# Attention with routed experts: a table region per expert, a new split of the slot lists, weight copies ahead, three output banks

**Profiler page.** The page is one execution under the profiler, slowest core; times in us unless marked ns, Lnnn a source line. Parts: engine busy times, 40 slices in busy tenths (PEclk is TensorE's granted clock), DMA queues, the critical chain, the costliest instruction groups (busy, mean ns, idle before and its releaser), DMA issues.

```text
span 253.1 us, 4844 instructions
## 1 busy us (share of the span) xinstructions
PE 227.6 (90%) x1318; PEld 172.7 (68%) x1318; DVE 174.4 (69%) x664; ACT 131.9 (52%) x312; POOL 102.6 (41%) x166
## 2 busy tenths in 40 slices
PE   6989999999999999999999989999746589999950
PEld 5867666777677767767777657678545568888840
DVE  3376553968977877986876895857688667666640
ACT  2337577368358358557644454664403156666620
POOL 3870020120640550451340350173327678767670
PEclk9999999999999999999999999999976589999996
DMA  4999980010200120210020125421002273764100
GB/s 122 293 340 372 336 206 21 0 43 17 91 22 0 44 84 0 85 42 4 21 105 4 62 65 167 109 85 34 22 0 76 74 202 97 195 193 136 35 3 0
DMA packets 18838, 24.08 MB, mean 95 GB/s; under 512 B 4617, under 2 KB 14092, under 8 KB 18812
## 3 DMA queue, kind: packets, MB, share of 16 engines
q1 hardware_dynamic: 14747, 12.22, 17.7%
q0 software_dynamic: 4064, 11.56, 13.0%
HBM read 10.12 MB, written 12.01 MB: 87 GB/s over the span
## 4 chain that ended last, share of the span: by engine, by line
PE 77%; DVE 10%; DMA 4%; issue 2%; ACT 2%; SPq 1%; POOLq 0%; POOL 0%; DVEq 0%; ACTq 0%
PE ps_u L1027 21%; PE ps_s L1007 17%; PE ps_t L1016 10%; PE ps_s L1094 8%; PE ps_s L1086 7%; PE ps_m L1055 3%; PE ps_s L1079 2%; PE ps_m L1037 2%; PE ps_m L989 2%; PE ps_m L1049 1%; DMA block_in<-expert_rows 1%; DVE neg_max L527 1%; PE ps_s L997 1%; PE ps_m L982 1%; DMA wv_sb<-in_L_attn_Wv 1%
## 5 line engine op out<-in xcount | busy, mean ns | idle before, releaser
L1027 PE MATMUL ps_u<-probsT,values 128*128 128x512 f32 x128 | 65.8, 600 | 1.6 <-ACT probsT L864 1.6
L1007 PE MATMUL ps_s<-keysT,qT 128*128 128x512 f32 x192 | 54.2, 419 | 1.2 <-DVE keysT L518 0.6
L864 ACT COPY probsT<-ps_t 128x512 f32<-128x512 f32 x56 | 31.9, 588 | 37.5 <-PE ps_t L1016 37.4
L447 POOL DMA_INDIRECT expert_rows<-pay,position x32 | 32.3, 1008 | 42.6 <-DVE scan L662 34.0
L456 POOL DMA_INDIRECT out<-block_out,block_in x39 | 38.5, 988 | 24.9 <-DVE block_out L739 20.9
L856 ACT ACTIVATE probs<-ps_s,neg_max 128x1024 f32<-128x1024 f32 x32 | 35.8, 1118 | 21.8 <-DVE neg_max L527 21.6
L527 DVE TENSOR_REDUCE neg_max<-ps_s 128x1 f32<-128x1024 f32 x32 | 39.1, 1223 | 9.4 <-PE ps_s L1007 8.0
L1007 PEld LDWEIGHTS ps_s<-keysT,qT 128*128 128x128 f32 x192 | 34.9, 188 | 13.2 <-issue 4.4
L1016 PEld LDWEIGHTS ps_t<-ident,probs 128*128 128x128 f32 x256 | 30.6, 141 | 12.1 <-issue 6.3
L1016 PE MATMUL ps_t<-ident,probs 128*128 128x128 f32 x256 | 37.2, 273 | 0.0
L901 ACT ACTIVATE hiddenT<-ps_s,block_w 128x128 f32<-128x128 f32 x78 | 24.4, 364 | 17.1 <-PE ps_s L1086 17.0
(11 more groups left out here) (131 smaller groups left out, 292.4 us busy)
## 6 DMA issues: line engine op xcount, KB each, us to landing
block_in<-expert_rows SPq DMA_DIRECT2D x39, 130.0 KB, 2.3
expert_rows<-pad_rows POOLq DMA_DIRECT2D x1, 2600.0 KB, 20.2
expert_rows<-pad_rows POOLq DMA_DIRECT2D x1, 2470.0 KB
values<-xn SPq DMA_DIRECT2D x8, 256.0 KB, 2.3
w_sb<-in_L_ffn_w SPq DMA_DIRECT2D x1, 1024.0 KB, 19.5
w_sb<-in_L_ffn_w SPq DMA_DIRECT2D x2, 512.0 KB, 18.2
out<-block_out,block_in POOLq DMA_INDIRECT x39, 2.4
x_all<-in_L_attn_x SPq DMA_DIRECT2D x2, 256.0 KB, 2.9
```

Of the source, the lines that this page charges most:

```text
L447: pool.indirect_dma_start(out=table[:, :], out_offset=bass.IndirectOffsetOnAxis(ap=position[:, s, j:j + 1], axis=0), in_=pay[:, s, j, :], ...
L864: act.copy(probsT[:, c % 2, :], ps_t[c % 2][:, :]).then_inc(pT_copied[c % 2], 1)
L1007: last = pe.matmul(ps_s[j % 2][:, h * G:(h + 1) * G], qT[:, g % 2, qh, j * P:(j + 1) * P], keysT[:, kh, at:at + G], start=(n == 0), stop=( ...
L1027: pe.matmul(ps_u[:, :], values[:, c, :], probsT[:, c % 2, :], start=(c == 0), stop=(c == KC - 1)).then_inc(mixed, 1)
```

**Starting point.**

| what | value |
|---|---|
| time, median of 3 | 255.06 us (255.01 to 255.96) |
| profiled execution | 254.84 us, of which the recorded span is 253.1 us |
| PE, PEld (weight load) busy | 90%, 68% of the span |
| DVE (VectorE), ACT (ScalarE), POOL (GpSimd) busy | 69%, 52%, 41% |
| granted TensorE clock, mean | 0.964 of full speed |
| chain that ended last | PE 77%, DVE 10%, DMA 4%, issue 2%, ACT 2% |

**Computes.**

```python
x = x + attention(layernorm(x))          # q, k, v from 128x128 weights; softmax(q k^T) * 128**-0.5 @ v
z = layernorm(x)
scores = softmax(z @ w_router + b_router)
p, e = max(scores), argmax(scores)       # per token: a probability and one expert
h = relu(z @ w1[e] + b1[e])
x = x + (h @ w2[e] + b2[e]) * p
```

**Change tried.** The table gets a region of 4096 + 128 rows for each expert, so a row's place is its expert's region start plus a running count. Placement shrinks from 20 steps to 5. The table is not filled in advance. When all counts are known, SyncE (5 experts) and ScalarE (3) each write 128 padding rows behind the last row of a region. One more block of padding serves unused slots. The expert of a slot is no longer read from the loaded rows but from the list, which stays in SBUF, on one partition, where SyncE, TensorE and VectorE read it. The lists hold 13, 4 and 22 slots; the second is ordered a group earlier, the third after output 11. w1 copies have four buffers instead of two. From slot 6 on the down product alternates among three PSUM banks. VectorE's slot work is split in two (`weights_of`, `output_of`), and the interleaving of slots with the last two groups is rewritten.

```diff
-    ROW = 2 * D + 4
+    ROW = 2 * D + 2
+    REGION = B * N + P
-    RING = 16
+    RING, W1_RING = 16, 4
-    STAGES = ((GROUPS - 4, full(GROUPS - 4)), (GROUPS - 2, full(GROUPS - 2) - full(GROUPS - 4)),
-              (GROUPS - 1, BLOCKS - full(GROUPS - 2)))
+    STAGES = ((GROUPS - 4, full(GROUPS - 4)), (GROUPS - 3, full(GROUPS - 3) - full(GROUPS - 4)),
+              (GROUPS - 1, BLOCKS - full(GROUPS - 3)))
+    PADS_ON_SP = 5
...
-        ps_down = ps_s[1][:, G:G + D]
+        LATE = 6
+        def ps_down(d):
+            return (ps_s[1][:, G:G + D], ps_t[1][:, 0:D], ps_u[:, 0:D])[d % 3 if d >= LATE else 0]
+        def last_in_same_bank(d):
+            if d <= LATE:
+                return d - 1
+            return d - 3 if d - 3 >= LATE else None
...
+        def pad_region(eng, engine, e):
+            at = nc.values_load_multi_w_load_instructions(base_i[0:1, e:e + 1], engines=[engine], ...)[1][0]
+            eng.dma_start(table[bass.ds(at, P), :], pad_rows[:, :]).then_inc(pads_out, 16)
...
     # SyncE
-                sp.wait_ge(ordered, n + 1)
-                sp.dma_start(block_order[lo:hi, :], order_i[0:count, n:n + 1], ...)
-                sp.wait_ge(order_out[n], 16)
-                sp.dma_start(order_row[0:1, lo:hi], block_order[lo:hi, :].rearrange("n c -> c n"), ...)
-                sp.wait_ge(order_in[n], 16)
+                if r == LAST:
+                    sp.wait_ge(base_known, 1)
+                    for e in range(PADS_ON_SP):
+                        pad_region(sp, mybir.EngineType.SP, e)
+                    sp.wait_ge(pads_out, 16 * E)
+                    sp.wait_ge(unused_out, 16)
...
     # GpSimd
-            for n, (lo, hi) in enumerate(((0, BLOCKS // 2), (BLOCKS // 2, BLOCKS))):
-                pool.dma_start(table_columns[:, lo:hi, :],
-                             pad_rows[:, :].unsqueeze(1).to_broadcast([P, hi - lo, ROW])).then_inc(rows_out[n], 16)
+            pool.dma_start(table_blocks[UNUSED, :, :], pad_rows[:, :]).then_inc(unused_out, 16)
...
             scale_x1(LAST - 1)
-            scatter_outputs(0, 5)
+            scatter_outputs(0, 2)
             number_rows(LAST - 1)
+            scatter_outputs(2, 3)
+            scatter_rows(LAST - 1)
+            scatter_outputs(3, 4)
             scale_x1(LAST)
-            scatter_outputs(5, 6)
-            scatter_rows(LAST - 1)
-            scatter_outputs(6, 7)
             number_rows(LAST)
+            scatter_outputs(4, 8)
             scatter_rows(LAST)
-            scatter_outputs(7, BLOCKS)
+            scatter_outputs(8, BLOCKS)
...
     # VectorE
+            def weights_of(a):
+                expert_at[a] = expert_of(dve, mybir.EngineType.DVE, a)
+                wait(dve, b_relu, a - W1_RING + 1)
+                dve.tensor_copy(block_w1[a % W1_RING], w1_sb[:, bass.ds(expert_at[a], 1), :]...).then_inc(b_w1, 1)
...
+                for n in range(len(STAGES) - 1):
+                    if r == STAGES[n][0]:
+                        note_base(r)
+                        order_blocks(n)
+                if g == LAST:
+                    dve.wait_ge(experts_in, 16 * (2 + 2 * HC))
+                    for a in range(W1_RING):
+                        weights_of(a)
...
+            choose(LAST)
+            output_of(7)
+            weights_of(12)
+            probability(LAST)
+            place_rows(LAST)
+            tell_base()
+            output_of(8)
...
+            output_of(11)
+            weights_of(16)
             order_blocks(2)
+            for a in range(12, LAST_LIST):
+                output_of(a)
+            weights_of(LAST_LIST)
+            weights_of(LAST_LIST + 1)
+            for a in range(LAST_LIST + 2, BLOCKS):
+                weights_of(a)
+                output_of(a - 2)
...
     # TensorE; rows_in, up and down are the three parts of the slot
             moe(6)
             attend(LAST)
-            count(LAST - 1)
             moe(7)
+            moe(8)
+            moe(9)
             transpose_xn2(LAST)
+            moe(10)
             router(LAST)
-            moe(8)
+            moe(11)
             count(LAST)
-            for a in range(9, BLOCKS + 2):
+            for a in range(12, LAST_LIST):
                 moe(a)
...
```

More of the change, by code:

```diff
@@ L35 @@
 EPS = 1e-5
-ROUTE_STEPS = 20
+ROUTE_STEPS = 5
 WARM_START, WARM_NORM, WARM_SPLIT = 12, 18, 10
@@ L150, in build_layer @@
[L150 to L157, removed]
+        whole = N * B // P
+        numbers = sb("numbers", [P, E * whole + 2 * E + BLOCKS], I32)
+        full_at = sb("full_at", [P, E, whole])
@@ new lines, in build_layer @@
+        region_block = sb("region_block", [P, E])
+        slot = sb("slot", [P, BLOCKS])
+        one_each = sb("one_each", [P, E])
+        base_then = sb("base_then", [P, E])
+        reached = sb("reached", [1, E, whole])
+        ready = sb("ready", [1, E])
+        taken = sb("taken", [1, E])
+        upto = sb("upto", [1, E + 1])
+        first_id = sb("first_id", [1, E])
+        past = sb("past", [1, BLOCKS, E + 1])
+        inside = sb("inside", [1, BLOCKS, E])
+        slot_id = sb("slot_id", [1, BLOCKS, E])
@@ L159, in build_layer @@
+        order_f = sb("order_f", [1, 2, BLOCKS])
+        order = sb("order", [1, 2, BLOCKS], I32)
         block_in = [sb(f"block_in{n}", [P, ROW])[:, :] for n in range(RING)]
         block_T = [sb(f"block_T{n}", [P, P])[:, :] for n in range(2)]
-        block_w1 = [sb(f"block_w1{n}", [P, H + HC])[:, :] for n in range(2)]
+        block_w1 = [sb(f"block_w1{n}", [P, H + HC])[:, :] for n in range(W1_RING)]
         hiddenT = [sb(f"hiddenT{n}", [P, H])[:, :] for n in range(2)]
@@ L227, in build_layer @@
         ordered = sem("ordered")
-        order_out = [sem(f"order_out{n}") for n in range(len(STAGES))]
-        order_in = [sem(f"order_in{n}") for n in range(len(STAGES))]
+        base_known = sem("base_known")
+        pads_out = sem("pads_out")
+        unused_out = sem("unused_out")
         rows_out = [sem(f"rows_out{n}") for n in range(2)]
@@ L266, in build_layer, with stage_of, listed @@
         LN2_STEPS = 2 * T + 1
-        POSITION_STEP = 16
+        POSITION_STEP = 5
         PICK_STEPS = 6
-        CONSTS = 4 + E + T + 1 + 5 + 1 + 5
+        CONSTS = 4 + E + 1 + 1 + 3 + 4 + 4
         ps_in = ps_s[0][:, 0:P]
         ps_up = lambda a: (ps_s[0][:, G:G + H], ps_s[1][:, 0:H])[a % 2]
-        ps_down = ps_s[1][:, G:G + D]
+        LATE = 6
[5 more added lines that the diff above has]
+            return d - 3 if d - 3 >= LATE else None
+        LAST_LIST = FIRST[len(STAGES) - 1]
+        def stage_of(a):
+            return sum(a >= FIRST[n] for n in range(1, len(STAGES)))
         def loaded(eng, a):
             eng.wait_ge(b_in[a % RING], 16 * (a // RING + 1))
-        def expert_of(eng, engine, a):
[L283 to L287, removed]
+        def listed(eng, engine, row, a, top):
+            eng.wait_ge(ordered, stage_of(a) + 1)
+            return nc.values_load_multi_w_load_instructions(
+                order[0:1, row, a:a + 1], engines=[engine], min_val=0, max_val=top,
+                skip_runtime_bounds_check_because="a block of the table or an expert, by the ordering's arithmetic")[1][0]
+        def expert_of(eng, engine, a):
+            return listed(eng, engine, 1, a, E - 1)
+        def pad_region(eng, engine, e):
+            at = nc.values_load_multi_w_load_instructions(
+                base_i[0:1, e:e + 1], engines=[engine], min_val=e * REGION, max_val=e * REGION + B * N,
+                skip_runtime_bounds_check_because="a region's start and a count of tokens")[1][0]
+            eng.dma_start(table[bass.ds(at, P), :], pad_rows[:, :]).then_inc(pads_out, 16)
         block = ctx.enter_context(nc.Block())
@@ L320, in _ @@
                 load_values(b)
-            for n, (r, count) in enumerate(STAGES):
-                lo, hi = FIRST[n], FIRST[n + 1]
-                sp.wait_ge(ordered, n + 1)
-                sp.dma_start(block_order[lo:hi, :], order_i[0:count, n:n + 1],
-                             allow_slow_non_contiguous=True).then_inc(order_out[n], 16)
-                sp.wait_ge(order_out[n], 16)
-                sp.dma_start(order_row[0:1, lo:hi], block_order[lo:hi, :].rearrange("n c -> c n"),
-                             allow_slow_non_contiguous=True).then_inc(order_in[n], 16)
-                sp.wait_ge(order_in[n], 16)
-                for parity in range(2):
[L332 to L336, removed]
+            for n, (r, _) in enumerate(STAGES):
+                if r == LAST:
[4 more added lines that the diff above has]
+                    sp.wait_ge(unused_out, 16)
+                for parity in range(2):
+                    sp.wait_ge(rows_out[parity], 16 * T * len(range(parity, r + 1, 2)))
+                for a in range(FIRST[n], FIRST[n + 1]):
+                    which = listed(sp, mybir.EngineType.SP, 0, a, UNUSED)
                     if a >= RING:
@@ L415, in _ @@
[L415 to L420, removed]
```

(211 more changed lines are left out.)

228 lines of the change are left out of this document (44 added, 184 removed).

**Outcome.** Run time went down by 1.3%.

| what | before | after |
|---|---|---|
| time, median of 10 each | 255.03 us (253.17 to 256.18) | 252.25 us (250.44 to 254.23) |
| ratio after to before | | 0.9873, 95% interval 0.9833 to 0.9914 |
| profiled execution, span | 254.84, 253.1 us | 251.5, 249.4 us |

By the medians the change is 2.8 us (1.1%) faster. The ratio leaves out one of the ten executions of after, a slow one of 254.23 us, and so gives 1.3%. The forecast was 249.2 us with a range of 245.0 to 253.5.

The account below looks back on a forecast made before the run. The chain of slots after the last attention group was taken as the bound: 207.5 + 22 x 1.28 + 3.1 = 238.8 us, 239.6 with low-clock slots, 5.8 us less; so 249.2 us, 8 in 10 between 245.0 and 253.5.

Parts of the forecast that it names:

- One bank bounds the slots, and with three banks GpSimd is next, at 1.28 us: After the last attention group: one output bank holds slots at 1.43 us; three open it, leaving VectorE and GpSimd, 1.28 us.
- 26 slots run from 205.6 us to the end of the last output scatter at 245.41 us: Kernel before: from slot 13's rows arriving, 26 slots take 39.8 us to the end of the last output scatter.
- not pace: End of the kernel before: the part of 39.8 us beyond 26 slots at 1.41 us, 3.1 us, kept in the forecast.
- The rows of list 3 arrive at 207.5 us: Start of list 3: no DRAM trip for the order, but longer ordering behind outputs 8 to 11 on VectorE; 207.5 us.
- 0.8 us for slots at the low clock: After the wait for list 3: some slots at the low clock move the end from 238.8 to 239.6 us.
- Shorter placement is eaten by the second ordering: Placement and list ordering: the time saved by shorter placement is used up by the second ordering, so no gain counted.
- The way to slower: VectorE's ordering and copies delay everything: rows at 213 us, cold TensorE at 2.05 us for 8 slots, end near 262 us; slower 0.12.

**Why the forecast was right in kind and twice too large.**

The main cause of the 2.8 us: the three output banks open the loop of down product, bias and next down product, which held a slot at 1.39 to 1.43 us, and GpSimd's indirect DMAs, one every 1.28 us, now set the pace and the end. Put alone into the kernel before, the banks brought it from 254.97 to 253.15 us (ratio 0.992, 0.9889 to 0.9951). With the banks taken out of the third list of the changed kernel alone, it took 254.23 us (ratio to before 0.9985, 0.9954 to 1.0016), no gain that the times could tell. What the rest of the change won, it lost again: counted from VectorE's first row maximum, the last output scatter began at 229.4 us in the profile of before, at 226.8 us with the banks alone and at 227.1 us with the whole change. By the medians the whole change is 0.9 us faster than the banks alone; whether that is more than noise isn't shown.

Point by point, with the times of two profiles always counted from that row maximum:

- *One bank bounds the slots, and with three banks GpSimd is next, at 1.28 us.* Right. The kernel before with three banks and the changed kernel both issue every 1.28 us from some point to the end, and the changed kernel with one bank in its third list falls back to 1.39 us. The figure was picked from a span of 1.22 to 1.3 us, for GpSimd's gap was read as 0.23 us and is 0.30.
- *26 slots run from 205.6 us to the end of the last output scatter at 245.41 us.* Misread. The row in the chain of waits was the end of the scatter of slot 37; the last one runs from 245.87 to 246.84 us. By luck this did not move the forecast gain, since the 3.1 us added as "not pace" came from the same row and is too small by the same 1.4 us. Also, that GpSimd itself was behind until 219 us in the kernel before was not seen: there, the pace of the single bank cost only 2.7 us, where 26 slots at 0.13 us were reckoned as 3.4.
- *The rows of list 3 arrive at 207.5 us.* This is the step that failed most. They came at 208.14 us in an execution that had begun 1.33 us earlier, so 2 us late. The ordering that was to delay them, done at 203.6 us, wasn't the last to come. SyncE waited for the padding behind the regions, which landed at 205.0 us, and for the last group's rows, which landed at 205.2 us, 5.38 us after their last scatter began; the median of such scatters is 2.7 us. All DMA together moved 155 to 202 GB/s in these 10 us. With the padding written twice the last scatter of rows took 9.1 us to land, the first load of list 3 was issued 6.2 us later, and the kernel was 5.3 us slower. The Trainium skill ("DMA: Bandwidth & Descriptors", section "Issuing engines are not separate DMA queues") states that DMAs started by different engines run on the same 16 DMA engines and interleave. The trace agrees: the more padding SyncE and ScalarE wrote, the later GpSimd's rows landed (the last scatter took 4.1 and 3.4 us beside none, in the kernel before without and with the three banks, 5.38 us beside one set and 9.1 us beside two). What the single late padding costs in time stays open, as no kernel without it was run.
- *0.8 us for slots at the low clock.* Too small. TensorE ran dry at 205.4 us, was granted 0.61 of full speed from 205 to 210 us and 0.50 from 210 to 215 us, and the first up products of list 3 took 1.20 us in place of 0.68. In the changed kernel with 28 transposes put into that wait, the clock stayed at 1.00, 1.7 us of GpSimd's waiting went and the last scatter began 1.7 us earlier (250.81 us; the interval overlaps with that of the change).
- *Shorter placement is eaten by the second ordering.* Half right. VectorE reached the last attention group 1.7 us earlier, and it was lost, but to another cause: the last group's places became known 0.9 us later than before, after three stalls of TensorE of 2.34, 0.46 and 2.53 us, each for an output on VectorE that stood behind norm, router or residual work. With two of these outputs moved up, the first stall became a wait of 1.44 us for the norm and the third shrank to 1.95 us; the last scatter began 1.6 us earlier, but the time, 251.56 us, can't be told from that of the change.
- *Left out of the sum.* The last group's rows begin 1.2 us earlier, though their places are known later, because GpSimd no longer stands in the middle of group 6's rows when they come; and one more output is done before them, 1.3 us. These two terms are as large as the 2.3 us by which the last scatter begins earlier, and they pay for the 2.8 us lost at the head of list 3, of which 2.5 us are GpSimd waiting.
- *The way to slower.* Late rows and a cold TensorE did come, but 2.0 us late and not 5.5, and GpSimd had nine outputs of lists 1 and 2 to issue meanwhile. They cost 2.8 us; the reckoning had put the end near 262 us, 13 us above the forecast.

So 5.8 us were forecast, and in the profiles the last scatter begins 2.3 us earlier. Of the 3.5 us between, the arrival of list 3 makes 2.0 us and the clock behind it 0.9 us; 0.6 us is not assigned. The pace was right, and these two terms were mis-sized. That 252.25 us lies inside the range is owed to the width of the range, not to the sum.

**What to carry to other kernels.**

When one loop is about to be opened, count the whole queue of the next engine from its last common point: here 36 issues at 1.28 us from the last group's rows gave the end of the kernel before with three banks to 0.2 us, while a sum over slots did not. A write that is moved from an idle stretch to the point where everything waits can become part of that wait: here 5 MB of early padding became 8 writes of 129 KB that landed 0.2 us ahead of the rows, and doubling them held up both. And a wait ahead of a TensorE stage is to be priced with the low clock behind it, here 1.7 us.

**What was not expected of the hardware.**

- An indirect DMA of 128 rows has a steady rhythm on GpSimd where it waits for nothing: 0.97 us busy and 0.30 us of gap, 1.28 us, in all eight kernels and with few exceptions, for rows of 1,032 bytes as for outputs of 512 bytes.
- With eight more writes of 129 KB from SyncE and ScalarE, a scatter of rows from GpSimd beside them took 9.1 us to land in place of 5.38, and the last of the writes landed 7.72 us after it was issued, against 5.3 us for the last one in the changed kernel.
- 28 transposes that compute nothing, 3.2 us of TensorE time in a wait, kept the granted clock at 1.00 where it had been 0.61 and 0.50, and the last scatter began 1.7 us earlier.
